# One instruction of 512 columns for each V job's bank, on ScalarE and on VectorE

### What does this kernel compute?

```python
xn = _layernorm(x, axis=-1)
q = jnp.einsum('ntc,hdc->nhtd', xn, w_q)          # k and v alike
a = jnp.einsum('nhtd,nhsd->nhts', q, k) / math.sqrt(64)
a = jax.nn.softmax(jnp.where(causal, -jnp.inf, a), axis=3)
att = jnp.einsum('nhts,nhsd->nthd', a, v).reshape(n, t, -1) @ w_o

s = jnp.einsum('btd,dm->btm', xn, Win) + bin_
h = jax.nn.relu(s[..., None] * W1 + b1)
ffn = jnp.einsum('btm,md->btd', jnp.einsum('btmh,mh->btm', h, W2) + b2, Wout) + bout
return x + att + ffn
```

### Which lines change?

ScalarE and VectorE each handled a V job's bank in two instructions of 256 columns, with the semaphore raised by the second. Now each does it in one instruction of 512 columns over both blocks, which raises the same semaphore.

```diff
                 elif kind == "V":
                     q, half = (which // 2) % QUADS, which % 2
 
-                    for j in range(2):
-                        last = nc.scalar.activation(v_hi[:, q, 2 * half + j, :, 0:D],
-                                                    src[:, j * 256:(j + 1) * 256].rearrange("p (h d) -> p h d", d=D),
-                                                    ACT.Copy, scale=1 / WS)
-                    last.then_inc(hi_done, 1)
+                    nc.scalar.activation(v_hi[:, q, 2 * half:2 * half + 2, :, 0:D], src[:, :].rearrange("p (j h d) -> p j h d", h=4, d=D),
+                                         ACT.Copy, scale=1 / WS).then_inc(hi_done, 1)
...
                 elif kind == "V":
                     q, half = (which // 2) % QUADS, which % 2
-                    for j in range(2):
-                        last = V.scalar_tensor_tensor(
-                            v_lo[:, q, 2 * half + j, :, :], src[:, j * 256:(j + 1) * 256].rearrange("p (h d) -> p h d", d=D),
-                            1 / WS, v_hi[:, q, 2 * half + j, :, 0:D], ALU.mult, ALU.subtract)
-                    last.then_inc(job_read, 1)
+                    V.scalar_tensor_tensor(v_lo[:, q, 2 * half:2 * half + 2, :, :], src[:, :].rearrange("p (j h d) -> p j h d", h=4, d=D),
+                                           1 / WS, v_hi[:, q, 2 * half:2 * half + 2, :, 0:D], ALU.mult, ALU.subtract).then_inc(job_read, 1)
```

### What does the profiler show before the change?

The page is one execution under the profiler, slowest core; times in us unless marked ns, Lnnn a source line. Parts: engine busy times, 40 slices in busy tenths (PEclk is TensorE's granted clock), DMA queues, the critical chain, the costliest instruction groups (busy, mean ns, idle before and its releaser), DMA issues.

```text
span 665.3 us, 21461 instructions
## 1 busy us (share of the span) xinstructions
PE 609.0 (92%) x7312; PEld 419.8 (63%) x7312; DVE 594.0 (89%) x1949; ACT 552.6 (83%) x1107; POOL 457.5 (69%) x521
## 2 busy tenths in 40 slices
PE   2468999999999999999999999999999999999784
PEld 1125676677757776677766776677767776677452
DVE  5787999999989999999999999999999999889732
ACT  3238898889989898889988899889988899789771
POOL 3005697758876697658876598658876598668871
PEclk9669999999999999999999999999999999999996
DMA  9442443244323443344334343343334343433100
GB/s 256 99 95 50 97 95 80 69 97 114 83 66 93 96 105 77 79 96 97 84 80 97 89 101 76 90 98 90 85 84 97 81 102 77 96 90 95 28 1 17
DMA packets 67597, 58.28 MB, mean 88 GB/s; under 512 B 8608, under 2 KB 67104, under 8 KB 67488
## 3 DMA queue, kind: packets, MB, share of 16 engines
q1 hardware_dynamic: 67488, 56.91, 35.7%
HBM read 4.32 MB, written 2.10 MB: 10 GB/s over the span
## 4 chain that ended last, share of the span: by engine, by line
DVE 46%; PE 39%; issue 7%; SPq 3%; POOL 2%; ACT 1%; DMA 0%; DVEq 0%; POOLq 0%; ACTq 0%
DVE approx L634 14%; PE job L731 13%; PE score L731 10%; PE y L731 8%; DVE qk L604 5%; DVE y L661 4%; PE approx L731 4%; DVE mx L634 4%; DVE v_lo L598 4%; DVE yT L607 4%; DVE p_lo L654 3%; DVE mx L641 3%; PE job L766 2%; SPq L294 1%; SPq L310 1%
## 5 line engine op out<-in xcount | busy, mean ns | idle before, releaser
L398 POOL TENSOR_TENSOR p_lo<-p,p_hi 128x512 f16<-128x512 f32 x256 | 308.1, 1208 | 141.9 <-ACT p_hi L486 141.9
L634 DVE CUSTOM_DVE_ANT_0 approx<-approx,maskb 128x512 f32<-128x512 f32 (+3 forms) x512 | 242.6, 506 | 24.3 <-PE approx L731 22.1
L479 ACT ACTIVATE p<-score 128x512 f32<-128x512 f32 x320 | 194.1, 607 | 55.3 <-PE score L731 50.7
L731 PE MATMUL score<-stack 128*128 128x512 f16 (+7 forms) x1024 | 223.2, 302 | 0.5 <-ACT p L479 0.4
L486 ACT ACTIVATE p_hi<-p 128x512 f16<-128x512 f32 x320 | 205.9, 644 | 1.7
L731 PE MATMUL y<-v_hi,p_hi 128*128 128x65 f16 x1280 | 149.8, 195 | 6.2 <-POOL p_lo L398 4.2
L731 PE MATMUL y<-v_lo,p_hi 128*128 128x64 f16 x1280 | 150.0, 194 | 0.0
L731 PE MATMUL y<-v_hi,p_lo 128*128 128x65 f16 x1280 | 149.9, 193 | 0.0
L731 PEld LDWEIGHTS y<-v_hi,p_hi 128*128 128x128 f16 x1280 | 120.1, 98 | 25.7 <-POOL p_lo L398 6.0
L731 PE MATMUL approx<-stack 128*128 128x512 f16 (+3 forms) x512 | 123.2, 303 | 9.6 <-DMA stack<-qk 6.2
L731 PEld LDWEIGHTS y<-v_lo,p_hi 128*128 128x128 f16 x1280 | 118.7, 98 | 8.0
(11 more groups left out here) (78 smaller groups left out, 968.5 us busy)
## 6 DMA issues: line engine op xcount, KB each, us to landing
stack<-qk SPq DMA_DIRECT2D x384, 128.0 KB, 2.4
xs<-x_dram SPq DMA_DIRECT2D x8, 256.0 KB, 5.7
out_dram<-res SPq DMA_DIRECT2D x8, 256.0 KB, 2.6
stack<-mrow SPq DMA_DIRECT2D x64, 2.0 KB
w_raw<-wqT_dram SPq DMA_DIRECT2D x1, 512.0 KB, 3.8
w_raw<-wkT_dram SPq DMA_DIRECT2D x1, 512.0 KB, 6.3
w_raw<-wvT_dram SPq DMA_DIRECT2D x1, 512.0 KB, 7.1
w_raw<-wo_dram SPq DMA_DIRECT2D x1, 512.0 KB, 8.5
```

Source lines behind the costliest of these rows:

```text
L398: pool.tensor_tensor(p_lo[:, p % 2, s], p32[:, p % 2, s], p_hi[:, p % 2, s], ALU.subtract).then_inc(p_lo_pool, 1)
L479: nc.scalar.activation(p32[:, p % 2, c * 512:(c + 1) * 512], score_bank[(CH * p + c) % 2][:, :], ACT.Exp, scale=SCALE).then_inc(exp_done, 1)
L634: last = V.tensor_tensor_reduce(src[:, at:at + w], src[:, at:at + w], maskb[:, T - w:T], 1.0, LOWEST, ALU.add, ALU.max, mx[:, b, h * TT + ...
L731: return nc.tensor.matmul(o, l, r, start=start, stop=stop)
```

### How fast was the old version?

| what | value |
|---|---|
| time, median of 3 runs | 665.25 us (664.42 to 668.27) |
| the profiled execution | 667.12 us, span 665.3 us |
| busy in the span | PE 609.0, DVE 594.0, ACT 552.6, POOL 457.5 us |
| the chain that ended last, by engine | DVE 46%; PE 39%; issue 7% |
| of that chain, by line | DVE approx L634 14%, PE job L731 13%, DVE qk L604 5%, DVE v_lo L598 4% |
| mean granted clock of TensorE | 0.974 of full speed |

### What was predicted before the run?

VectorE and TensorE were both nearly full, with the middle's chain running down VectorE. About 2.3 to 4.2 us of VectorE's 4.1 to 7.5 us saving would reach the end, ScalarE's adding little: 662.3 us, range 658.3 to 666.3.

### Faster or slower?

Change in run time: -0.23%.

The changed kernel took 664.65 us (median of 22 runs, 662.34 to 665.86) against 665.5 us in 22 runs of the kernel before. The ratio is 0.9977, with a 95% interval of 0.9967 to 0.9987: 0.23% faster, about 1.5 us by the ratio (0.0023 x 665.5) and 0.85 us by the medians, and so within half a per cent. The forecast was 3.0 us (665.25 to 662.3).

The account below looks back on a forecast made before the run.

Parts of the forecast that it names:

- the size of the saving on the engines: V jobs: one whole-bank instruction saves 0.064 us a job on VectorE, 4.1 us over 64 jobs; ScalarE 4.4 us in all.
- The larger 0.12 us a job, read from the chain: VectorE's V jobs: pair 0.61 to 0.66 us of chain, whole bank 0.54 to 0.55; saving 0.06 to 0.12 a job.
- ScalarE's share would add little: ScalarE's saving brings v_hi earlier, but VectorE waited for v_hi only 2.0 us in all, so it adds little.
- a bit over half of VectorE's saving lies on the path: v_lo: about 27 of its 47.8 us lie on the chain, so 2.3 to 4.2 us of saving reach the end.
- TensorE's near-full time caps the gain: Between fill and drain TensorE is busy 78.36 of 80 us, which limits the gain; no size given for the cap.
- The forecast of the other side: Whole-bank access through v_hi's 65-element rows runs slower: 0.828 us an instruction, VectorE gains 5.2 us work, about 668 us; slower 0.10.

### Why the gain was half of what was forecast

**The main cause: TensorE sets the pace of the batches, its short stops behind GpSimd included, and time freed on VectorE turns into waiting.** The clearest run had GpSimd's p_lo (the low part of the probabilities) cut to 8 of 512 columns, so that VectorE's small instruction on a pair's eight maxima, which TensorE needs next, took 176 ns on average and not 512. A batch then took 73.18 us with two instructions for each V job's bank and 73.18 us with one, TensorE busy for 80.00 of 80 us in both. In the kernel as it is, taking nearly all of VectorE's V work away after the first batch (19.5 us of its busy time) gave 663.86 us against 664.65 us, and VectorE's wait ahead of one group of its instructions rose from 6.3 to 24.9 us.

**What was right: the size of the saving on the engines.** The prediction took the fixed cost of an instruction from busy times that allow for overlap, 0.064 us a V job on VectorE and 0.069 us on ScalarE, and not from the mean durations, which would have promised 144 ns a job. VectorE's v_lo lost 4.2 us (4.1 forecast) and ScalarE's v_hi 4.1 us (4.4 forecast). The larger 0.12 us a job, read from the chain, did not come: start to start VectorE's saving was 0.05 us a job (0.40 us over the 8 jobs of a batch). The forecast that ScalarE's share would add little fits too: VectorE had waited only 2.0 us for v_hi, and waits 1.9 us now.

**The step that failed: that a bit over half of VectorE's saving lies on the path.** It came from v_lo's 4% of the chain of waits, and gave 2.3 to 4.2 us; the ratio of the runs gives about 1.5 us, 664.65 us where 662.3 was forecast, and in the batches only 0.1 of some 0.5 us arrived. That the time lies in the range of 658.3 to 666.3 us says little, since the 665.5 us of the kernel before lie in it too. The chain in the middle ran down VectorE instruction after instruction, and the prediction read that as VectorE setting the pace. It only shows that VectorE's instructions followed each other there with few waits. TensorE had hardly a gap either, with 78.36 us of 80, which was set aside because the ends of matmuls are modelled; the prediction did say that TensorE's near-full time caps the gain, but the sum has no term for the cap. The chain goes through one engine at each step, also where two are full: it read VectorE 46% and TensorE 39% before, and VectorE 38% and TensorE 46% after, and VectorE 20% and TensorE 67% with most of VectorE's V work left out, so a share of it could not be used as a share of the gain. What TensorE waited for is the better question: in the whole kernel before its matmuls waited for v_lo once, for 1.0 us, and its weight loads eight times, for 2.4 us. The Trainium skill, Perfetto Trace Analysis, section Identifying the Most-Contended Engine, warns that the matmul busy share is no good measure of how close TensorE is to its roofline, and would judge by the share of peak FLOPs reached and by the busy share of the weight loads instead. The weight loads were busy 54.86 of the 80 us, which looks like room; the runs decide here, and they say that TensorE was the pace, room or no room.

**Where the saving went.** The merge took about 0.5 us from VectorE's V work in each batch, by 0.064 us a job; start to start in the timeline it was 0.40 us. Of that 0.26 us came back in the small instruction on the maxima, which grew from 3.52 to 3.78 us a batch (start to start too), because it starts earlier but still ends with GpSimd's p_lo. A batch became only 0.1 us shorter. The sum over the kernel, read at the last of these instructions in the kernel before and in the changed one, is 1.2 us (629.01 and 627.80 us):

```profile
628.06 0.95 DVE L641 TENSOR_SCALAR mx<-mx 128x8 f16<-128x8 f32 x1
```

```profile
626.85 0.95 DVE L635 TENSOR_SCALAR mx<-mx 128x8 f16<-128x8 f32 x1
```

Of that, 0.5 us was there before the first batch's first slot was over (64.99 and 64.49 us). It is not the merge's: with two instructions for each bank and GpSimd's p_lo cut from the third pair of heads on, the same instruction ended at 64.45 us. So the batches themselves gave about 0.7 us.

**A part of the 1.5 us is the clock at the end of the kernel.** The two profiled executions differ by 3.2 us of span (665.3 and 662.1 us), and 2.0 us of it fall after that last instruction. There the granted clock was different, 0.80 of full speed from 630 to 665 us in the kernel before and 0.90 in the changed one (third figure from the right), after 25.03 and 24.99 us of matmuls in the 30 us ahead of it; so TensorE stood longer at the lower of its two levels, 1.2 GHz, in the first:

```profile
630.00:665.00 35.00, 23.57 (x262) 15.83 (x261) 10.28 (x23) 15.26 (x28) 18.39 (x22) 0.80 0.03 9
```

```profile
630.00:665.00 35.00, 19.84 (x245) 13.62 (x243) 9.35 (x21) 14.20 (x27) 17.12 (x21) 0.90 0.03 9
```

That varied from execution to execution of the same kernel: 10 of 22 runs of the changed kernel had a mean clock of 0.981 or more, with spans of 660.5 to 662.6 us, and the other 12 had 0.974 to 0.976 and 662.8 to 664.0 us. Of the 26 runs of the kernel before with a clock on record, one had 0.981 and none more. At the same mean clock of 0.976, with nine runs of each, the median spans are 663.5 us before and 663.0 us after: 0.5 us, close to what the batches gave. Whether the change makes the better end likelier was not tried, and stays open.

**The forecast of the other side.** The price that was named for slower, a slow pass over v_hi's rows of 65 columns, didn't come: the whole bank took 682 ns on VectorE, as qk's plain 512 columns do (683 ns).

### What carries over to other kernels?

When two engines are both nearly full, the chain of waits goes through either of them, and a small change can turn it over, so its share of a line must not be turned into a share of the gain. Ask instead what the other full engine would do if this one were quicker: it was busy for 98% of the stretch here, and with its stops removed a batch took 73.18 us whatever VectorE saved. A long duration on a tiny instruction can be a wait, and here it pointed at the thing to go after: cutting GpSimd's p_lo short, which leaves work out and so only shows the price, took 24 us off (0.0362 x 665.8), where saving 128 instructions took off 1.5. And look at the clock of the runs before a difference of a microsecond is put down to the change.

### What did the runs show of the hardware?

A VectorE instruction on 8 columns, from and to SBUF, took between 0.17 and 0.97 us. In the kernel before 31 of 64 took over 0.3 us, and each of these ended within 0.05 us after a GpSimd instruction did, 29 of them after p_lo and two after an addition, with no semaphore between the two. With p_lo cut to 8 columns its mean fell from 512 to 176 ns and the kernel from 665.8 to 642.15 us. The Trainium skill, SBUF — State Buffer, section SBUF: two separate sides, tells of a port pair that VectorE and GpSimd share as an exclusive lock, held for a whole instruction, where VectorE's operation has two SBUF inputs or runs in a two-port mode; the trace agrees with such a lock, with the numbers above, and no run shows the mode of the small instruction. VectorE's own p_lo, which reads two SBUF tensors, fell from 789 to 687 ns in the same run.

One instruction fewer on a PSUM bank was worth about 0.064 us of busy time on VectorE and on ScalarE alike, less than half of what the difference of the mean durations (2 x 414 - 682 = 146 ns on VectorE, 2 x 405 - 616 = 194 ns on ScalarE) would suggest, because the end of one instruction overlaps with the start of the next: in the changed kernel a whole bank mostly took 0.68 us on VectorE, with the next instruction starting 0.60 us after it, and 0.60 us on ScalarE, with the next after 0.50 us.
